# Caps and floor against constants in PSUM, WKV units in two halves, silu written into h_sh, and a new instruction order before the experts

## Chip, cores and metric

The kernel runs on 1 core of one Trainium2 chip. The metric is the device time of one execution in microseconds. The engines have separate in-order queues (TensorE = PE, VectorE = DVE, ScalarE = ACT, GpSimd = POOL, SyncE = SP, which issues the plain transfers) and meet only at semaphores.

## What is computed

Two layers on x (4 x 512 x 512), each a bidirectional WKV recurrence followed by a feed-forward part; `side` is k and v at once.

```python
ek = exp(min(k, 30)); ekv = ek * v
a = a * decay + ekv_t;  b = b * decay + ek_t        # scans over t, forward (nf, df) and backward (nb, db)
euk = exp(min(u + k, 30))
num = nf + nb - ekv + euk * v;  den = df + db - ek + euk
out = sigmoid(x) * (num / max(den, 1e-8)) * (0.8 + 0.2 * tf)
x = x + moe(out) + shared(out)      # layer 0: 64 experts, top 6, capacity 64; shared: silu(h Wg) * (h Wu) @ Wd, width 704
x = x + (silu(out2 Wg) * (out2 Wu)) @ Wd2           # layer 1, out2 from the WKV of layer 1, width 2048
```

All is fp32.

## The kernel before

**Units.** A unit is 128 channels of one batch row over all T = 512 steps, a tile of 128 x 512. Layer 0 has 16 (four batch rows b of four). Four units make `x0` of a batch row, kept in a ring of nine tiles (`passing`, `lasting`).

**First part (up to `idx_ready`).** For each unit: `cap_key` (DVE, L859, min(k, 30)), `exp_key` (ACT, L506), the key product `ekv` (POOL, L413), `den_scans` and `num_scans` (DVE, L876/L877 and L884/L885, forward and backward; decay is a PSUM column read along T), the sums of den (POOL, L415 and L418) and of num (L423, L426) with the bonus product `dv` between (L421), the gate (L429, times sigmoid(x)), `cap_bonus` (DVE, L865), `exp_bonus` (ACT), `floor_den` (DVE, L870), a first guess of 1/den as exp(-ln(den)) (ACT, L517 and L519) and `ratio` (DVE, L893, L895, L901), which refines it and writes x0. `unit_step` puts DVE's part in one order: den scans, ratio of the unit before, num scans, cap_key, floor, cap_bonus. `ek` and `eu` exist once, side tiles twice.

Around the units stand, once per batch row: router logits (PE, L1310), softmax, `probabilities`, `token_keys`, transposes of x0 to rows (`turn_rows`, `copy_row`) and of the keys (`turn_mask`, `copy_keys`), and the shared feed-forward: six `shared_gate_up(b, m)` (PE, L1323, the last half as wide), `shared_silu` (ACT, L558, PSUM to the one tile `silu_sh`), `shared_h` (DVE, L984, times the up half into `h_sh`), and four `shared_down_rows` (PE, L1335) with `shared_y` (ACT). Batch row 3's, and the down product of row 2, run later, between experts. `slot_rounds(n, ...)` on DVE finds each expert's top 64 tokens in three passes of eight rounds, and `idx_ready` (L1102) marks the finished slot table.

The order of every engine's queue in this part is written out by hand, call by call. An instruction that waits holds up all behind it on its engine. ACT loads a table when it changes between the exp/ln, sigmoid and silu functions.

**Experts.** 64 in turn: gather of token rows (POOL, indirect DMA), gate/up (PE, L1395), silu, product, transpose, down, scatter-add. Weights of experts 0 to 3 are loaded in the first part. Those of expert n+4 follow when expert n has read its own. The 16 WKV units of layer 1 run beside this on DVE and POOL, one per four experts.

**Last part.** Layer 1's feed-forward, three matmuls in a rounded format for one in fp32 (L1498, L1511).

## Time and profile before

| | |
|---|---|
| median of 3 runs | 1325.92 us (1323.94 to 1327.6) |
| profiled execution, its own time | 1323.89 us |
| its span, first to last instruction | 1322.1 us |
| PE busy | 1141.4 us (86%) |
| DVE busy | 743.4 us (56%) |
| ACT busy | 493.2 us (37%) |
| POOL busy | 434.6 us (33%) |
| HBM read, written | 230.57 MB, 28.05 MB |

Busy shares are means over stages with different limits, so they say little by themselves. The first part ends about 314 us after the start, the experts about 750. "Idle before" names the time an engine stood before an instruction and what ended it. L876 is line 876 of the kernel.

### The profile page before, as it was taken

The numbers are of one execution on the slowest core, as the hardware profiler recorded it, in microseconds if no ns is written. First come the engines' busy times: TensorE is split into PE (matmuls) and PEld (weight loads), VectorE is DVE, ScalarE is ACT, GpSimd is POOL, SyncE is SP. The second block draws the span as 40 slices with busy tenths as digits, with TensorE's granted clock in tenths as the row PEclk, the third lists the DMA queues.
The fourth block names the chain that finished last, engine by engine and source line by source line (L and its number), as shares of the span: only waits on it lengthen the run. The fifth ranks groups of instructions, "written<-read, shape, count | busy, mean of one in ns | idle before, by whom it ended". The sixth has DMA issues, their size and how long they took to land.

```text
span 1322.1 us, 15829 instructions
## 1 busy us (share of the span) xinstructions
PE 1141.4 (86%) x5237; PEld 726.1 (55%) x5237; DVE 743.4 (56%) x1034; ACT 493.2 (37%) x868; POOL 434.6 (33%) x309
## 2 busy tenths in 40 slices
PE   2762876797999989998888659999999999999997
PEld 1321333353444444444443348888888888888886
DVE  7975989875664555545555443345435543454432
ACT  4343335222333433333333243345334533453331
POOL 6762746301775766656665500000000000000000
PEclk9785978898999999999899869999999999999999
DMA  6731221022999999999999953221622262224220
GB/s 232 286 138 56 100 95 60 24 88 69 352 366 356 364 363 363 367 371 360 353 348 350 351 175 119 97 79 68 248 101 85 72 246 96 95 72 151 95 72 32
DMA packets 67258, 254.98 MB, mean 193 GB/s; under 512 B 8032, under 2 KB 16480, under 8 KB 58272
## 3 DMA queue, kind: packets, MB, share of 16 engines
q1 hardware_dynamic: 55424, 236.36, 49.3%
q0 software_dynamic: 11776, 17.83, 6.0%
q8 instruction: 38, 0.62, 0.2%
q14 instruction: 20, 0.16, 0.0%
HBM read 230.57 MB, written 28.05 MB: 196 GB/s over the span
## 4 chain that ended last, share of the span: by engine, by line
PE 49%; DMA 20%; DVE 17%; issue 4%; ACT 4%; POOL 4%; SPq 2%; POOLq 0%; DVEq 0%; ACTq 0%
PE bank L1498 27%; DMA gu_raw<-in_moe_gu 14%; PE bank L1511 12%; PE bank L1395 4%; DMA acc_even<-y_e,sidx_now 4%; PE bank L1335 2%; DVE wkv_tmp L859 2%; DVE wkv_tmp L865 1%; PE bank L1323 1%; DVE wkv_tmp L884 1%; DVE cond_sb L870 1%; DVE wkv_tmp L877 1%; DVE wkv_tmp L876 1%; DVE wkv_tmp L885 1%; DVE slot_key L1000 1%
## 5 line engine op out<-in xcount | busy, mean ns | idle before, releaser
L1498 PE MATMUL bank<-x1f_hi,dn_hi 128*128 128x512 f32 x512 | 200.8, 392 | 5.8 <-DVE x1f_lo L1213 3.2
L1395 PE MATMUL bank<-gu_raw,xs 128*64 128x352 f32 x1024 | 178.9, 495 | 30.1 <-DMA gu_raw<-in_moe_gu 29.3
L1498 PE MATMUL bank<-x1f_lo,dn_hi 128*128 128x512 f32 x512 | 199.9, 390 | 0.0
L1498 PE MATMUL bank<-x1f_hi,dn_lo 128*128 128x512 f32 x512 | 199.8, 390 | 0.0
L1187 DVE TENSOR_TENSOR gu_raw<-gu_raw,bank 128x512 f32<-128x512 f32 x64 | 44.0, 687 | 209.1 <-ACT gu_raw L763 209.1
L1395 PEld LDWEIGHTS bank<-gu_raw,xs 128*64 128x64 f32 x1024 | 72.3, 144 | 135.6 <-issue 90.3
L763 ACT ACTIVATE gu_raw<-bank 128x512 f32<-128x512 f32 x64 | 38.3, 598 | 259.5 <-PE bank L1498 259.5
L1498 PEld LDWEIGHTS bank<-x1f_hi,dn_hi 128*128 128x128 f32 x512 | 96.5, 189 | 28.5 <-ACT gu_raw L746 5.1
L1498 PEld LDWEIGHTS bank<-x1f_hi,dn_lo 128*128 128x128 f32 x512 | 96.5, 189 | 20.3
L1498 PEld LDWEIGHTS bank<-x1f_lo,dn_hi 128*128 128x128 f32 x512 | 96.5, 189 | 19.9
L1511 PE MATMUL bank<-x1f_hi,dn_hi 128*128 128x512 f32 x256 | 100.3, 392 | 0.2 <-DVE x1f_lo L1189 0.2
L1511 PE MATMUL bank<-x1f_hi,dn_lo 128*128 128x512 f32 x256 | 99.7, 389 | 0.0
L1511 PE MATMUL bank<-x1f_lo,dn_hi 128*128 128x512 f32 x256 | 99.6, 389 | 0.0
L1419 PE MATMUL bank<-dn_raw,hs 128*64 128x256 f32 (+1 forms) x768 | 97.2, 387 | 1.8 <-ACT hs L674 1.4
L1175 DVE TENSOR_TENSOR dn_lo<-dn_raw,dn_hi 128x1024 fp32r<-128x1024 f32 x64 | 78.3, 1224 | 31.5 <-ACT dn_hi L734 31.5
L1323 PE MATMUL bank<-passing,sgu 128*128 128x512 f32 x176 | 91.3, 665 | 1.3 <-DVE h_sh L984 1.3
L1132 DVE SCALAR_TENSOR_TENSOR h_e<-silu_e,w_odd,bank 64x352 f32<-64x352 f32 x32 | 18.6, 582 | 113.4 <-ACT silu_e L668 99.2
L680 ACT ACTIVATE y_e<-bank 128x256 f32<-128x256 f32 x64 | 24.4, 381 | 149.5 <-DMA acc_even<-y_e,sidx_now 76.5
L456 POOL DMA_INDIRECT acc_odd<-y_e,sidx_now x32 | 64.3, 2009 | 45.4 <-ACT sidx_now L681 39.6
L1189 DVE TENSOR_TENSOR x1f_lo<-gu_raw,x1f_hi 128x512 fp32r<-128x512 f32 x64 | 44.3, 692 | 59.3 <-ACT x1f_hi L769 59.3
L456 POOL DMA_INDIRECT acc_even<-y_e,sidx_now x32 | 50.8, 1589 | 70.0 <-ACT sidx_now L681 67.5
L734 ACT ACTIVATE dn_hi<-dn_raw 128x1024 fp32r<-128x1024 f32 x64 | 67.3, 1051 | 5.4 <-DMA dn_raw<-in_ffn_w 5.4
(156 smaller groups left out, 1963.0 us busy)
## 6 DMA issues: line engine op xcount, KB each, us to landing
gu_raw<-in_moe_gu SPq DMA_DIRECT2D x64, 1408.0 KB, 22.9
dn_raw<-in_ffn_w SPq DMA_DIRECT2D x64, 768.0 KB, 4.4
dn_raw<-in_moe_down SPq DMA_DIRECT2D x64, 512.0 KB, 21.7
dn_raw<-in_moe_tail SPq DMA_DIRECT2D x64, 192.0 KB, 23.2
side_sb<-in_side_u SPq DMA_DIRECT2D x32, 256.0 KB, 4.8
x_rows<-xrow SPq DMA_DIRECT2D x4, 1152.0 KB, 4.7
x_sb<-in_x_u SPq DMA_DIRECT2D x8, 512.0 KB, 4.0
acc_even<-y_sh SPq DMA_DIRECT2D x16, 256.0 KB, 4.3
```

What stands on the lines that cost most here:

```text
L456: pool.indirect_dma_start((acc_even, acc_odd)[s], bass.IndirectOffsetOnAxis(ap=sidx_now[:, s:s + 1], axis=0), y_e[:, s, :], None, compute_ ...
L734: act.activation(dn_hi[:, r % 2, 0:FGU], dn_raw[:, r, 0:FGU], ACT.Copy).then_inc(S["w_gu_hi_ready"], 1)
L763: act.activation(fsilu[r % 2], gate_bank[r % 2][:, :], ACT.Silu).then_inc(f_silu[r % 2], 1)
L859: V.tensor_scalar(ek, side_sb[:, unit % 2, :], EXP_CAP, None, ALU.min).then_inc(S["key_capped"], 1)
L1175: V.tensor_tensor(dn_lo[:, r % 2, 0:FGU], dn_raw[:, r, 0:FGU], dn_hi[:, r % 2, 0:FGU].bitcast(F32), ALU.subtract).then_inc(w_gu_lo[r], 1)
L1187: V.tensor_tensor(fh[r % 2], fsilu[r % 2], up_bank[r % 2][:, :], ALU.mult).then_inc(f_h[r % 2], 1)
L1189: V.tensor_tensor(fh_lo[r % 2], fh[r % 2], fh_hi[r % 2].bitcast(F32), ALU.subtract).then_inc(f_lo[r % 2], 1)
L1323: mm = pe.matmul(dst[:, :], sgu[:, j, (2 * m + side) * P:(2 * m + side + 1) * P], x0_of(b, j)[:, :], start=j == 0, stop=j == NJ - 1, skip_ ...
L1395: mm = pe.matmul(moe_bank[s][side * CAP:(side + 1) * CAP, 0:I], xs[:, s4, j, :], gu_raw[:, at:at + I], start=j == 0, stop=j == NJ - 1)
L1419: mm = pe.matmul(row_bank[s][side * CAP:(side + 1) * CAP, 0:HC], hs[0:rows, s, k * CAP:(k + 1) * CAP], dn_raw[0:rows, s4, at:at + HC], sta ...
L1498: mm = pe.matmul(dst[:, :], w[:, s, at:at + P], x[c % 2][:, j * T:(j + 1) * T], start=j == 0 and n == 0, stop=j == NJ - 1 and n == 2)
L1511: mm = pe.matmul(bank[ct][:, :], w[:, s, at:at + P], h[s], start=first and n == 0, stop=last and n == 2, skip_group_check=True)
```

## The change

- The two caps and the floor are done as tensor-with-tensor instructions whose second operand is a PSUM column (`cap_col`, `floor_col`, set once), in place of an immediate.
- `unit_step` is split into `den_half` (den scans, ratio of the unit before, cap_key of the next) and `num_half` (num scans, floor, cap_bonus of the next). `ek` exists twice (`ek_of`), the side tile three times (`side_of`). On POOL the gate of a unit moves behind the key product of the next.
- silu goes from PSUM into `h_sh`, and `shared_h` multiplies there; `silu_sh` is gone, and with it ACT's wait for the product of the tile before.
- `exp_key` is separated from `rest` (first guess and exp_bonus). The queues of all five engines get a new order. `shared_gate_up(2, 4)` moves behind `turn_slots` and `(2, 5)` behind expert 0.
- `sgu` is loaded in four pieces, and side tiles one unit further ahead. `mkey` shares `pexp`.

```diff
+        cap_col, floor_col = bank[0][:, NU:NU + 1], bank[0][:, NU + 1:NU + 2]
...
+        def side_of(unit):
+            return side_third if unit % 3 == 2 else side_sb[:, unit % 3, :]
+        def ek_of(unit):
+            return ek_odd if unit % 2 else ek
...
-                if unit + 2 < NU:
-                    load_early_side(unit + 2)
+                if unit + 3 < NU:
+                    load_early_side(unit + 3)
...
-            sp.dma_start(sgu[:, :, :], shared_gu).then_inc(S["sgu_in"], DMA)
+            load_early_side(2)
+            sp.dma_start(sgu[:, 0, :], shared_gu[:, 0, :]).then_inc(sgu_in[0], DMA)
             load_ahead(0)
+            sp.dma_start(sgu[:, 1, :], shared_gu[:, 1, :]).then_inc(sgu_in[1], DMA)
+            load_ahead(1)
+            for j in range(2, NJ):
+                sp.dma_start(sgu[:, j, :], shared_gu[:, j, :]).then_inc(sgu_in[j], DMA)
+            load_ahead(2)
...
-            for unit in range(2, 6):
+            for unit in range(3, 7):
                 load_ahead(unit)
-                load_gu(Expert(0, unit - 2), first=True)
-                load_dn(Expert(0, unit - 2), first=True)
-            load_ahead(6)
+                load_gu(Expert(0, unit - 3), first=True)
+                load_dn(Expert(0, unit - 3), first=True)
+            store_x0(0)
+            store_rows(0, 0)
+            load_ahead(7)
+            store_rows(0, 1)
+            load_ahead(8)
+            store_rows(0, 2)
             first_summand(0)
-            load_ahead(7)
+            load_ahead(9)
+            store_rows(0, 3)
             first_summand(1)
...
-            def early_unit(unit):
-                v = side_sb[:, unit % 2, :]
+            def key_product(unit):
                 pool.wait_ge(S["e_ready"], unit + 1)
                 if unit:
                     pool.wait_ge(S["scans_done"], unit)
-                pool.tensor_tensor(ekv[:, :], ek[:, :], v, ALU.mult).then_inc(S["ekv_ready"], 1)
+                pool.tensor_tensor(ekv[:, :], ek_of(unit)[:, :], side_of(unit)[:, :], ALU.mult).then_inc(S["ekv_ready"], 1)
...
+            def den_sum(unit):
...
+            def bonus_product(unit):
                 if unit:
                     pool.wait_ge(S["num_summed"], unit)
-                pool.tensor_tensor(dv[:, :], eu[:, :], v, ALU.mult).then_inc(S["dv_ready"], 1)
+                pool.wait_ge(S["bonus_ready"], unit + 1)
+                pool.tensor_tensor(dv[:, :], eu[:, :], side_of(unit)[:, :], ALU.mult).then_inc(S["dv_ready"], 1)
...
+            def num_sum(unit):
...
                 pool.tensor_tensor(num[:, :], num[:, :], dv[:, :], ALU.add).then_inc(S["num_summed"], 1)
+            def gated(unit):
                 pool.wait_ge(S["gate_ready"], unit // 2 + 1)
                 pool.wait_ge(S["num_summed"], unit + 1)
                 pool.tensor_tensor(num[:, :], num[:, :], x_sb[:, (unit // 2) % 2, unit % 2, :], ALU.mult).then_inc(S["numer_ready"], 1)
             pool.memset(y_sh[:, 0, :], 0.0).then_inc(S["zero_ready"], 1)
             for unit in range(NU):
-                early_unit(unit)
+                key_product(unit)
+                if unit:
+                    gated(unit - 1)
+                den_sum(unit)
+                bonus_product(unit)
+                num_sum(unit)
+            gated(NU - 1)
...
-                act.activation(ek[:, :], ek[:, :], ACT.Exp).then_inc(S["e_ready"], 1)
+                act.activation(ek_of(unit)[:, :], ek_of(unit)[:, :], ACT.Exp).then_inc(S["e_ready"], 1)
...
-            def ahead(unit):
-                exp_key(unit + 1)
+            def rest(unit):
                 first_guess(unit)
                 exp_bonus(unit + 1)
...
-                if b * SM + m:
-                    act.wait_ge(S["sh_h_ready"], b * SM + m)
-                act.activation(silu_sh[0:rows, :], gate_bank[m % 2][0:rows, :], ACT.Silu).then_inc(S["sh_silu_ready"], 1)
+                act.activation(h_sh[0:rows, m, :], gate_bank[m % 2][0:rows, :], ACT.Silu).then_inc(S["sh_silu_ready"], 1)
...
+            exp_key(1)
+            rest(0)
+            exp_key(2)
+            rest(1)
+            exp_key(3)
+            rest(2)
+            exp_key(4)
+            rest(3)
+            exp_key(5)
             gates(2)
             shared_silu(0, 0)
             shared_silu(0, 1)
...
-            ahead(4)
+            rest(4)
             softmax_exp(0)
-            ahead(5)
             copy_row(0, 0)
-            gates(3)
+            exp_key(6)
             shared_silu(0, 2)
             exp_tables()
             copy_row(0, 1)
-            ahead(6)
+            rest(5)
+            gates(3)
             shared_silu(0, 3)
             exp_tables()
             copy_row(0, 2)
-            ahead(7)
-            gates(4)
+            exp_key(7)
+            rest(6)
             shared_silu(0, 4)
             copy_row(0, 3)
+            shared_silu(0, 5)
+            gates(4)
+            exp_tables()
             copy_keys(0)
-            shared_silu(0, 5)
-            exp_tables()
-            ahead(8)
+            exp_key(8)
+            rest(7)
             shared_y(0, 0)
+            exp_key(9)
             shared_y(0, 1)
-            ahead(9)
+            rest(8)
+            shared_y(0, 2)
+            exp_key(10)
             softmax_exp(1)
-            shared_y(0, 2)
+            rest(9)
+            shared_y(0, 3)
             gates(5)
             exp_tables()
-            ahead(10)
-            shared_y(0, 3)
+            exp_key(11)
             shared_silu(1, 0)
             exp_tables()
-            ahead(11)
+            rest(10)
             copy_row(1, 0)
             gates(6)
             shared_silu(1, 1)
+            exp_tables()
             copy_row(1, 1)
+            exp_key(12)
             shared_silu(1, 2)
             exp_tables()
-            ahead(12)
             copy_row(1, 2)
+            rest(11)
             copy_keys(1)
             shared_silu(1, 3)
             exp_tables()
-            ahead(13)
-            softmax_exp(2)
+            exp_key(13)
+            rest(12)
             gates(7)
             shared_silu(1, 4)
+            exp_tables()
             copy_row(1, 3)
+            exp_key(14)
+            rest(13)
+            softmax_exp(2)
             shared_silu(1, 5)
             exp_tables()
...
+            rest(14)
+            for tt in range(1, 3):
                 shared_y(1, tt)
                 copy_row(2, tt)
             first_guess(NU - 1)
-            shared_y(1, TT - 1)
-            copy_row(2, TT - 1)
+            shared_y(1, 3)
+            copy_row(2, 3)
             copy_keys(2)
+            softmax_exp(3)
             shared_silu(2, 0)
...
             shared_silu(2, 1)
+            copy_keys(3)
             shared_silu(2, 2)
-            copy_keys(3)
-            for m in range(3, SM):
...
+                    if first and off == 0:
+                        shared_silu(2, SM - 1)
...
-                V.tensor_scalar(ek, side_sb[:, unit % 2, :], EXP_CAP, None, ALU.min).then_inc(S["key_capped"], 1)
+                vec.wait_ge(side_in[unit % 3], (unit // 3 + 1) * DMA)
+                if unit > 1:
+                    vec.wait_ge(S["scans_done"], unit - 1)
+                    vec.wait_ge(S["ekv_ready"], unit - 1)
+                V.tensor_tensor(ek_of(unit)[:, :], side_of(unit)[:, :], cap_col.to_broadcast([P, T]), ALU.min).then_inc(S["key_capped"], 1)
...
-                V.tensor_scalar(eu, side_sb[:, unit % 2, :], u_sb[:, unit:unit + 1], EXP_CAP, ALU.add, ALU.min).then_inc(S["bonus_capped"], 1)
+                    vec.wait_ge(S["den_ready"], unit)
+                V.scalar_tensor_tensor(out=eu, in0=side_of(unit)[:, :], scalar=u_sb[:, unit:unit + 1],
+                                       in1=cap_col.to_broadcast([P, T]), op0=ALU.add, op1=ALU.min).then_inc(S["bonus_capped"], 1)
...
-                V.tensor_scalar(den_inv, den[:, :], DEN_FLOOR, None, ALU.max).then_inc(S["den_floored"], 1)
...
+                V.tensor_tensor(den_inv, den[:, :], floor_col.to_broadcast([P, T]), ALU.max).then_inc(S["den_floored"], 1)
...
+            def den_half(unit):
+                vec.wait_ge(S["e_ready"], unit + 1)
                 if unit:
                     vec.wait_ge(S["den_floored"], unit)
-                den_scans(unit)
+                forward(unit, den, ek_of(unit), decay_first)
+                backward(unit, den_b, ek_of(unit), decay_first).then_inc(S["den_scanned"], 1)
                 if unit:
                     ratio(unit - 1)
-                    vec.wait_ge(S["wkv_ready"], unit)
-                num_scans(unit)
                 if unit + 1 < NU:
                     cap_key(unit + 1)
+            def num_half(unit):
+                vec.wait_ge(S["ekv_ready"], unit + 1)
+                if unit:
+                    vec.wait_ge(S["wkv_ready"], unit)
+                forward(unit, num, ekv, decay_first)
+                backward(unit, num_b, ekv, decay_first).then_inc(S["scans_done"], 1)
                 floor_den(unit)
                 if unit + 1 < NU:
                     cap_bonus(unit + 1)
...
-            unit_step(4)
+            den_half(4)
+            num_half(4)
             shared_h(0, 0)
             shared_h(0, 1)
             logit_max(0)
-            unit_step(5)
+            den_half(5)
+            num_half(5)
             shared_h(0, 2)
             probabilities(0)
-            unit_step(6)
+            den_half(6)
             shared_h(0, 3)
+            num_half(6)
             token_keys(0)
-            unit_step(7)
             shared_h(0, 4)
             shared_h(0, 5)
-            unit_step(8)
-            unit_step(9)
+            den_half(7)
+            num_half(7)
+            den_half(8)
+            num_half(8)
+            den_half(9)
             logit_max(1)
-            unit_step(10)
+            num_half(9)
             probabilities(1)
+            den_half(10)
+            num_half(10)
             shared_h(1, 0)
-            unit_step(11)
             token_keys(1)
+            den_half(11)
             shared_h(1, 1)
-            unit_step(12)
+            num_half(11)
+            den_half(12)
             shared_h(1, 2)
-            unit_step(13)
+            num_half(12)
             shared_h(1, 3)
+            den_half(13)
+            num_half(13)
+            shared_h(1, 4)
             logit_max(2)
             slot_rounds(0, 0, 3)
-            unit_step(14)
+            den_half(14)
+            shared_h(1, 5)
+            num_half(14)
             probabilities(2)
-            shared_h(1, 4)
-            shared_h(1, 5)
             token_keys(2)
-            unit_step(15)
-            slot_rounds(0, 3, 4)
+            den_half(15)
+            num_half(15)
+            slot_rounds(0, 3, 5)
             ratio(NU - 1)
-            slot_rounds(0, 4, 8)
+            slot_rounds(0, 5, 8)
             keep_best(0)
+            logit_max(3)
+            slot_rounds(1, 0, 3)
+            probabilities(3)
             shared_h(2, 0)
-            logit_max(3)
-            slot_rounds(1, 0, 2)
-            probabilities(3)
             token_keys(3)
+            slot_rounds(1, 3, 7)
             shared_h(2, 1)
-            slot_rounds(1, 2, 8)
+            slot_rounds(1, 7, 8)
             keep_best(1)
+            slot_rounds(2, 0, 4)
             shared_h(2, 2)
-            slot_rounds(2, 0, 5)
-            shared_h(2, 3)
-            slot_rounds(2, 5, 8)
+            slot_rounds(2, 4, 8)
...
+                    if first and off == 0:
+                        shared_h(2, SM - 1)
...
-            shared_h(2, 5)
+            shared_h(2, SM - 2)
...
+                pe.wait_ge(sgu_in[j], DMA)
...
+            shared_gate_up(0, 5)
             turn_mask(0)
-            shared_gate_up(0, 5)
...
             logits(1)
-            shared_down_rows(0, 2)
             shared_down_rows(0, 3)
             for m in range(3):
                 shared_gate_up(1, m)
                 turn_rows(1, m)
+            turn_mask(1)
             shared_gate_up(1, 3)
-            turn_mask(1)
+            turn_rows(1, 3)
+            shared_gate_up(1, 4)
             logits(2)
-            shared_gate_up(1, 4)
-            turn_rows(1, 3)
             shared_gate_up(1, 5)
             for tt in range(TT):
                 shared_down_rows(1, tt)
                 turn_rows(2, tt)
             turn_mask(2)
+            logits(3)
             shared_gate_up(2, 0)
-            for j in range(NJ):
-                logits(3, (j,))
             for tt in range(TT):
                 turn_rows(3, tt)
             shared_gate_up(2, 1)
+            turn_mask(3)
             shared_gate_up(2, 2)
-            turn_mask(3)
-            for m in range(3, SM):
-                shared_gate_up(2, m)
+            shared_gate_up(2, 3)
             turn_slots()
+            shared_gate_up(2, 4)
...
+                if off == 0:
+                    shared_gate_up(2, SM - 1)
```

## Rows read from the trace of the kernel before

**Rows 1.** Stretches: length, busy time (instructions) per engine, granted clock, DMA share, GB/s.

```profile
8.90:313.90 305.00, 208.10 (x573) 100.12 (x573) 257.45 (x363) 113.15 (x177) 150.83 (x112) 0.85 0.31 112
326.00:740.00 414.00, 378.29 (x2191) 175.61 (x2191) 224.12 (x329) 153.95 (x352) 265.24 (x180) 0.97 1.04 358
```

**Rows 2.** Timeline, DVE, end of the first part: start, duration, instruction.

```profile
313.94 0.28 DVE L1102 SCALAR_TENSOR_TENSOR sidx<-empty_f,scol,tok_h 128x64 f32<-128x64 f32 x1
...
318.83 0.28 DVE L1117 SCALAR_TENSOR_TENSOR wsel<-iota_e,pair_e,xg 128x64 f32<-128x64 f32 x1 [3.69 <-DMA xg<-x_rows,gidx_now]
```

**Rows 3.** Waits of DVE, 8 to 314 us: total, times, longest.

```profile
DVE h_sh L984 <- ACT silu_sh L558: 31.8, 8, 7.3
DVE cond_sb L893 <- ACT bank L519: 4.7, 1, 4.7
DVE wkv_tmp L876 <- ACT wkv_tmp L506: 2.4, 2, 1.6
DVE nmax L933 <- PE bank L1310: 2.2, 1, 2.2
```

**Rows 4.** Timeline, DVE, one unit (40.6 to 52 us).

```profile
40.57 1.21 DVE L876 TENSOR_TENSOR_SCAN wkv_tmp<-bank,wkv_tmp 128x512 f32<-128x512 f32 x1
...
42.81 0.65 DVE L893 TENSOR_TENSOR cond_sb<-cond_sb,bank 128x512 f32<-128x512 f32 x1
...
44.30 0.75 DVE L901 SCALAR_TENSOR_TENSOR passing<-wkv_tmp,neg_scale,cond_sb 128x512 f32<-128x512 f32 x1
45.09 1.22 DVE L884 TENSOR_TENSOR_SCAN wkv_tmp<-bank,wkv_tmp 128x512 f32<-128x512 f32 x1
46.23 1.19 DVE L885 TENSOR_TENSOR_SCAN wkv_tmp<-wkv_tmp,bank 128x511 f32<-128x511 f32 x1
47.53 1.52 DVE L859 TENSOR_SCALAR wkv_tmp<-side_sb 128x512 f32<-128x512 f32 x1
48.97 1.49 DVE L870 TENSOR_SCALAR cond_sb<-wkv_tmp 128x512 f32<-128x512 f32 x1
50.38 1.49 DVE L865 TENSOR_SCALAR wkv_tmp<-side_sb,u_sb 128x512 f32<-128x512 f32 x1
51.78 1.21 DVE L876 TENSOR_TENSOR_SCAN wkv_tmp<-bank,wkv_tmp 128x512 f32<-128x512 f32 x1
```

**Rows 5.** Timeline, DVE, the first cap, with POOL idle.

```profile
5.63 0.43 DVE L859 TENSOR_SCALAR wkv_tmp<-side_sb 128x512 f32<-128x512 f32 x1 [0.15 <-issue]
```

**Rows 6.** Timeline, POOL, the same unit.

```profile
42.97 1.27 POOL L415 TENSOR_TENSOR wkv_tmp<-wkv_tmp 128x512 f32<-128x512 f32 x1 [1.19 <-DVE wkv_tmp L877]
44.38 1.80 POOL L418 TENSOR_TENSOR wkv_tmp<-wkv_tmp 128x512 f32<-128x512 f32 x1
...
50.31 1.27 POOL L429 TENSOR_TENSOR wkv_tmp<-wkv_tmp,x_sb 128x512 f32<-128x512 f32 x1
51.54 1.45 POOL L413 TENSOR_TENSOR wkv_tmp<-wkv_tmp,side_sb 128x512 f32<-128x512 f32 x1
```

**Rows 7.** Timeline, 20 to 22 us: L901 on DVE, L415 on POOL.

```profile
20.75 1.86 DVE L901 SCALAR_TENSOR_TENSOR passing<-wkv_tmp,neg_scale,cond_sb 128x512 f32<-128x512 f32 x1
...
20.80 1.26 POOL L415 TENSOR_TENSOR wkv_tmp<-wkv_tmp 128x512 f32<-128x512 f32 x1
```

**Rows 8.** Groups of DVE by shape, 8 to 314 us: busy, mean ns, idle before.

```profile
L901 DVE SCALAR_TENSOR_TENSOR lasting<-wkv_tmp,neg_scale,cond_sb 128x512 f32<-128x512 f32 x8 | 8.2, 1026 | 1.1
...
L901 DVE SCALAR_TENSOR_TENSOR passing<-wkv_tmp,neg_scale,cond_sb 128x512 f32<-128x512 f32 x8 | 7.1, 890 | 1.1
```

**Rows 9.** Timeline, PE: gate/up pairs of the last batch, first two experts.

```profile
293.35 13.90 PE L1323 MATMUL bank<-passing,sgu 128*128 128x512 f32 x32
308.19 3.70 PE L1323 MATMUL bank<-passing,sgu 128*128 128x512 f32 x8 [0.94 <-DVE h_sh L984]
...
320.82 4.96 PE L1395 MATMUL bank<-gu_raw,xs 128*64 128x352 f32 x16 [0.80 <-issue]
...
326.76 2.59 PE L1395 MATMUL bank<-gu_raw,xs 128*64 128x352 f32 x16
```

More of the change, by code:

```diff
@@ L224, in load_early_side @@
             def load_early_side(unit):
-                load_side(unit, unit % 2, unit - 1 if unit > 1 else None)
+                if unit > 2:
+                    sp.wait_ge(S["dv_ready"], unit - 2)
+                sp.dma_start(side_of(unit)[:, :], side_u[unit]).then_inc(side_in[unit % 3], DMA)
             def load_x(pair):
@@ L574, in _ @@
             exp_tables()
-            for unit in range(3):
-                ahead(unit)
-            ahead(3)
+            exp_key(1)
[7 more added lines that the diff above has]
+            exp_key(5)
             gates(2)
@@ L624, in _ @@
             exp_tables()
-            ahead(13)
-            softmax_exp(2)
+            exp_key(13)
+            rest(12)
             gates(7)
             shared_silu(1, 4)
+            exp_tables()
             copy_row(1, 3)
+            exp_key(14)
+            rest(13)
+            softmax_exp(2)
             shared_silu(1, 5)
             exp_tables()
-            ahead(14)
-            for tt in range(TT - 1):
+            exp_key(15)
+            shared_y(1, 0)
+            copy_row(2, 0)
+            rest(14)
+            for tt in range(1, 3):
                 shared_y(1, tt)
@@ L645, in _ @@
             shared_silu(2, 1)
+            copy_keys(3)
             shared_silu(2, 2)
-            copy_keys(3)
-            for m in range(3, SM):
+            for m in range(3, SM - 1):
                 shared_silu(2, m)
@@ L684, in late_silu @@
                 act.wait_ge(S["sh_gu_done"], (B - 1) * SM + m + 1)
-                act.wait_ge(S["sh_h_ready"], (B - 1) * SM + m)
-                act.activation(silu_sh[0:rows, :], bank[6][0:rows, :], ACT.Silu).then_inc(S["sh_silu_ready"], 1)
+                act.activation(h_sh[0:rows, m, :] if isinstance(m, int) else h_sh[0:rows, bass.ds(m, 1), :], bank[6][0:rows, :], ACT.Silu).then_inc(S["sh_silu_ready"], 1)
             def late_out(n, tt):
@@ L915, in wkv_scans @@
                 vec.wait_ge(S["wkv_ready"], unit)
-                den_scans(unit, decay)
-                num_scans(unit, decay)
+                vec.wait_ge(S["e_ready"], unit + 1)
+                forward(unit, den, ek, decay)
+                backward(unit, den_b, ek, decay).then_inc(S["den_scanned"], 1)
+                vec.wait_ge(S["ekv_ready"], unit + 1)
+                forward(unit, num, ekv, decay)
+                backward(unit, num_b, ekv, decay).then_inc(S["scans_done"], 1)
             def wkv_ratio(unit, scale_at, dst):
@@ L983, in shared_h @@
                 vec.wait_ge(S["sh_silu_ready"], b * SM + m + 1)
-                V.tensor_tensor(h_sh[0:rows, m, :], silu_sh[0:rows, :], up, ALU.mult).then_inc(S["sh_h_ready"], 1)
+                V.tensor_tensor(h_sh[0:rows, m, :], h_sh[0:rows, m, :], up, ALU.mult).then_inc(S["sh_h_ready"], 1)
             PASS_AT = (keys[:, 2 * CAP:], keys[0:E, :], keys[0:E, CAP:])
@@ L1034, in _ @@
             for unit in range(4):
-                unit_step(unit)
+                den_half(unit)
+                num_half(unit)
             vec.wait_ge(S["const_in"], N_CONST * DMA)
-            unit_step(4)
+            den_half(4)
+            num_half(4)
             shared_h(0, 0)
@@ L1109, in late_h @@
                 vec.wait_ge(S["sh_silu_ready"], (B - 1) * SM + m + 1)
-                V.tensor_tensor(dst, silu_sh[0:rows, :], up, ALU.mult).then_inc(S["sh_h_ready"], 1)
+                V.tensor_tensor(dst, dst, up, ALU.mult).then_inc(S["sh_h_ready"], 1)
             def slot_weights(e, following=True):
@@ L1133, in hidden, with group @@
                                        in1=moe_bank[e.slot2][CAP:P, 0:I], op0=ALU.mult, op1=ALU.mult).then_inc(S["h_ready"], 1)
-            def group(i, unit, base=0, last=False, late=None):
+            def group(i, unit, base=0, first=False, last=False, late=None):
                 use = unit + -NU
@@ L1145, in group @@
                     if off == 0:
-                        wkv_clamp(unit, side_sb[:, 0, :], side_in[0], use + NU // 2)
+                        wkv_clamp(unit, side_sb[:, 0, :], side_in[0], use + (NU + 2) // 3)
                     elif off == 1:
@@ L1157, in _ @@
             LAST = E // 4 - 1
-            group(0, NU)
+            group(0, NU, first=True)
             with vec.Fori(1, TT + 1) as i:
@@ L1263, in _ @@
             pe.wait_ge(S["const_in"], N_CONST * DMA)
-            pe.wait_ge(S["sgu_in"], DMA)
             def tokens(e, first=False):
@@ L1346, in _ @@
             turn_rows(0, 3)
+            shared_gate_up(0, 5)
             turn_mask(0)
-            shared_gate_up(0, 5)
             pe.wait_ge(S["sdn_in"], 2 * DMA)
-            shared_down_rows(0, 0)
-            shared_down_rows(0, 1)
+            for tt in range(3):
+                shared_down_rows(0, tt)
             logits(1)
-            shared_down_rows(0, 2)
             shared_down_rows(0, 3)
@@ L1388, in gate_up @@
                     pe.wait_ge(S["pexp_ready"], B)
-                    pe.wait_ge(S["sh_h_ready"], 3 * SM)
+                    if e.off:
+                        pe.wait_ge(S["sh_h_ready"], 3 * SM - 1)
                 else:
```

52 lines of the change are left out of this document (18 added, 34 removed).

## The prediction

> **What bounds the kernel now.** I read the profile from the outside in. The stretches [rows 1] come first: in 326 to 740 us (the experts) the DMA share is 1.04, so that stretch lasts as long as its transfers; the feed-forward part behind it runs on TensorE. The change touches neither. It is about the part before, up to `idx_ready`, the slot table without which no expert token can be gathered. There PE, ACT and POOL each have much idle time, and DVE, which writes the last thing needed (L1102, end 314.2 [rows 2]), is busy 257.4 of 305 us. So I take the first part as DVE's: its work from start to start plus its waits.
>
> The waits of DVE [rows 3] are 31.8 + 4.7 + 2.4 + 2.2 = 41.1 us, of which 1.6 lie before its first scan at 8.9 (the window of [rows 1]). So 39.5 are waits and 305.3 - 39.5 = 265.8 us are work from start to start. Nearly all waits are for `silu_sh`.
>
> The work is best seen in one unit [rows 4]: 40.57 to 51.78, 11.21 us in which DVE waits for no other engine. Two caps and a floor (L859, L870, L865) take 1.44 + 1.41 + 1.40 = 4.25 of it, though L859 alone took 0.43 [rows 5]. POOL runs back to back meanwhile [rows 6]: the three read and write SBUF alone, and the last begins 0.07 after POOL's L429 and ends 0.29 after it. L893, with one operand in PSUM, takes 0.65 beside the same POOL work. L901, with two SBUF inputs, is held too: 1.86 in [rows 7], where POOL's L415 began beside it, against 0.75 in [rows 4].
>
> **Caps and floor.** Each gets a second tensor from PSUM (a column read 512 times) in place of an immediate. No row has min or max against a repeated PSUM column; the scan L876 reads such a column [rows 4]. Bounds: 0.43 (as fast as it is alone) and 1.52 (nothing gained). The nearest row is L893. A record overlaps the next by 0.08 (L859 is 1.52 long, its follower starts 1.44 later), so 0.65 to 0.70 cost 0.62 where nothing is waited for. I take 0.62.
>
> Alone in the machine the old form is the faster one: 0.43 against 0.65, 46 times, is 10 us lost. The Trainium skill ("VectorE: DVE Perf Modes", Why PSUM operands drop a tier) says just this, that any PSUM operand takes fp32 work out of the form that does two elements a cycle; by that rule alone the change would cost 10 us. The Trainium skill ("SBUF — State Buffer", Who interferes with whom) also says that an instruction in that form takes GpSimd's port pair or waits for it. The 1.5 beside POOL and the 0.43 without it [rows 4, 5] agree, so I go by the second.
>
> **A unit of DVE work.** A further 0.16 goes: L859 starts 1.30 after L885 since it waits for the scans, where L885 starts 1.14 after L884 [rows 4]; with two `ek` buffers, and `floor_den` behind the scans, nothing waits there. New unit: 11.21 - 4.25 - 0.16 + 3 x 0.62 = 8.66. For units 1 to 14 that is 14 x 2.55 = 35.7. Unit 0 saves 1.8 (two of its three meet POOL, 2 x 0.8, and 0.16). L901's 16 records hold 15.3 - 16 x 0.75 = 3.3 of being held [rows 8], which I count anew below. One shared product (0.6) moves behind `idx_ready`. Work: 265.8 - 35.7 - 1.8 - 3.3 - 0.6 = 224.4.
>
> **POOL becomes its equal.** Its seven instructions a unit start 1.23 apart, or 1.41 where one reads what the last wrote [rows 6]: 44.38 to 50.31 is 5.93 for four of them, 0.54 of it one held by L901. Seven are 5 x 1.23 + 2 x 1.41 = 9.0 us, more than 8.66. The new order is: two sums of num (2.64), key product (1.23), gate (1.23), then the den sums. DVE's L901 waits for the gate, 5.2 us after the last scan; its own queue (floor, cap, two scans, two steps of the reciprocal: 0.6 + 0.6 + 2.3 + 1.5, less an overlap) has it ready at 4.9. And POOL goes straight on to the den sum, as it went on to L415 in [rows 7]. So L901 is held until 6.4 and ends at 6.9. Cap (0.6) and two scans (2.3) follow: 9.9 per unit where DVE has nothing but units. That is 1.25 over 8.66, in units 2, 3, 4, 8, 9 and 12: 7.5. In units where DVE has other work too, POOL is ahead and its den sum starts at the end of the backward scan; L901 comes at that sum's end, 0.08 before POOL's next, and wins (44.30 against 44.38 [rows 4, 6]). So small a lead is lost at times: two losses of 1.1, 2.2.
>
> **The waits.** I step the queues with these durations and those of [rows 9]: 7.0 for a gate/up pair (13.90 for two), 3.7 for the last. Silu now goes into `h_sh`, so ACT no longer waits for the product of the tile before. What is left on DVE:
> - unit 1: the first bonus cap waits for POOL's `dv` (1.1), then gate and port (1.8): 2.9.
> - h(0,0) and h(0,1): PE needs some 5.0 and 6.5 after x0 of unit 3 (about 52; an estimate: 3.7 for its eight records with the logits ahead, clock low): 1.4 + 1.0.
> - h(0,2) to h(1,2): silu is done 1 to 8 us ahead, since each product stands in the middle of a unit or behind routing. Nothing.
> - unit 13: exp_key(13) stands behind silu(1,3), whose matmuls come late and cold after the mask turn: 1.4.
> - ratio(15): floor at about 198, ln and exp by 199, wanted at 201. Nothing; it cost 4.7 [rows 3].
> - key copies before the second and third top-64 pass: 0.7 each.
> - logits(3) now precede gate/up (2,0), so the 2.2 of L933 and the wait for h(2,0) go.
>
> Together 2.9 + 2.4 + 1.4 + 1.4 = 8.1, with the 7.5 above 15.6.
>
> `idx_ready`: 8.9 + 224.4 + 2.2 + 15.6 = 251.1, against 314.2: 63.1 earlier. PE is busy 208 of 305 us now [rows 1] and nearly full in the new part; that is B below. The SP queue is clear: a third side buffer is asked for a unit ahead, and `sgu` comes in four pieces, pieces 2 and 3 issued about 30 and wanted at 42 and 52. SP stands before `store_rows(0, 0)` until about 98, with side 9 issued before it and side 10 wanted at 112.
>
> **Behind idx_ready.** Gate/up (2,4), 7.0 of PE, now falls while the gather is in flight (4.9 from L1102 to L1117 [rows 2]): the tokens turn up to 3 late, but expert 0 then runs warm, 2.6 and not 4.96 [rows 9]: nothing. Gate/up (2,5), 3.7, stands between experts 0 and 1, so expert 1, its release of the next weight load, and the exps behind silu(2,5) come about 4 late. The weight queue is full from there on (share 1.04 [rows 1]) and makes none of it good: +4. If the queue never runs empty there, it is nothing.
>
> **Sum.** 63.1 - 4 = 59.1 less. The profiled run is 1323.9 (span 1322.1); the median of the runs is 1325.9. So 1264.8 and 1266.8; I say 1267.
>
> **Rivals.**
> - A. Forecast: two equal engines, 9.9 us in a bare unit. 1255 to 1278. Chance 0.52.
> - B. Waits come back: PE nearly full, and a silu that waits for it holds up the `exp_key` behind it. For it: [rows 3], 31.8 by one such queue. If half of the old 39.5 stays beyond my 15.6, +20: 1287. Against: no silu in my stepping is late by more than 1.4. 0.24.
> - C. DVE packs with no port loss and no wait: 8.9 + 224.4 = 233.3, 17.8 better: 1249. For it: the loss hangs on hundredths. 0.10.
> - D. The change does not do what it says: min against a PSUM column still waits for POOL. Units stay near 11.2, only the waits go: 1267 + 35.7 - 7.5 = 1295. Against: L893 is never held. 0.08.
> - E. Slower: nine silus stand ahead of a later exp_key; if each passes its full pair (7.0) on to DVE, 63 us: 1330. It decides only at nine of nine (59.1 / 7.0 = 8.4). Against: in my stepping PE is ahead of ACT in the first six. 0.03, and 0.01 that it stops within 0.3% of before (4 us, about what a measurement of this kernel can tell). The last 0.02 is spread.
>
> With C's end and B's the range is 1249 to 1291; A's own is 1255 to 1278. Faster 0.95, same 0.02, slower 0.03.
>
> **What would show it.** L1102 near 251. Caps and floor 0.62 to 0.70 in every unit. In bare units (2 to 4) a period of 9.9, L901 at 1.8, POOL idle under 1 us. DVE's waits for silu 5 us or less in place of 31.8. The stretch of the experts as long as before. It is wrong if L859 is still above 1, if L876 waits for ACT's exp in many units, or if the weight stretch grows by more than 6.

## The result and the profile after

The changed kernel takes 1272.5 us (median of 4, 1270.4 to 1273.7) against 1326.1 of the kernel before on the same chip: ratio 0.9595, 95% interval 0.9577 to 0.9614. The forecast was 1267, with 1249 to 1291 as its range. The profiled execution took 1272.3, span 1270.4.

First the stretches of the changed kernel (length; busy time of PE, PEld, DVE, ACT, POOL; granted clock; DMA share; GB/s), from DVE's first scan to the slot index, and of the experts, begun as far behind the index as in [rows 1]:

```profile
8.90:259.50 250.60, 197.96 (x551) 97.46 (x552) 232.07 (x363) 112.76 (x177) 148.05 (x112) 0.89 0.38 137
271.30:685.30 414.00, 379.13 (x2191) 175.83 (x2189) 224.38 (x328) 150.42 (x346) 262.56 (x178) 0.98 1.04 356
```

The second line is that of [rows 1] again: all of the gain lies in the first part. DVE is busy there for 93% of the time (84% before). Its timeline shows the slot index:

```profile
259.19 0.28 DVE L1172 SCALAR_TENSOR_TENSOR sidx<-empty_f,scol,onehot 128x64 f32<-128x64 f32 x1
```

It ends at 259.5, where [rows 2] have 314.2: 54.7 earlier, and 8.4 later than the forecast's 251.1. From there to the end it is 1270.4 - 259.5 = 1010.9, against 1322.1 - 314.2 = 1007.9: 3.0 longer, where I had 4. One unit of DVE, the counterpart of [rows 4]:

```profile
42.11 1.21 DVE L927 TENSOR_TENSOR_SCAN wkv_tmp<-bank,wkv_tmp 128x512 f32<-128x512 f32 x1
43.24 1.18 DVE L930 TENSOR_TENSOR_SCAN wkv_tmp<-wkv_tmp,bank 128x511 f32<-128x511 f32 x1
44.35 0.65 DVE L924 TENSOR_TENSOR cond_sb<-wkv_tmp,bank 128x512 f32<-128x512 f32 x1
44.93 0.73 DVE L918 SCALAR_TENSOR_TENSOR wkv_tmp<-side_sb,u_sb,bank 128x512 f32<-128x512 f32 x1
45.59 1.21 DVE L927 TENSOR_TENSOR_SCAN wkv_tmp<-bank,wkv_tmp 128x512 f32<-128x512 f32 x1
...
47.83 0.65 DVE L938 TENSOR_TENSOR cond_sb<-cond_sb,bank 128x512 f32<-128x512 f32 x1
48.52 0.69 DVE L940 SCALAR_TENSOR_TENSOR cond_sb<-cond_sb,bank 128x512 f32<-128x512 f32 x1
49.68 1.73 DVE L946 SCALAR_TENSOR_TENSOR lasting<-wkv_tmp,neg_scale,cond_sb 128x512 f32<-128x512 f32 x1 [0.47 <-POOL wkv_tmp L455]
51.34 0.67 DVE L911 TENSOR_TENSOR ek_odd<-side_third,bank 128x512 f32<-128x512 f32 x1
51.94 1.21 DVE L927 TENSOR_TENSOR_SCAN wkv_tmp<-bank,wkv_tmp 128x512 f32<-128x512 f32 x1
```

L911, L918 and L924 are the two caps and the floor, now 0.65 to 0.75 each in every unit, and L946 is the ratio's last step. The unit is 51.94 - 42.11 = 9.83 long (11.21 before; forecast 9.9). POOL meanwhile, against [rows 6]:

```profile
44.51 1.27 POOL L446 TENSOR_TENSOR wkv_tmp<-wkv_tmp 128x512 f32<-128x512 f32 x1 [0.56 <-DVE wkv_tmp L930]
...
48.38 1.26 POOL L455 TENSOR_TENSOR wkv_tmp<-wkv_tmp,x_sb 128x512 f32<-128x512 f32 x1
49.61 1.26 POOL L431 TENSOR_TENSOR wkv_tmp<-wkv_tmp 128x512 f32<-128x512 f32 x1
51.01 1.53 POOL L434 TENSOR_TENSOR wkv_tmp<-wkv_tmp 128x512 f32<-128x512 f32 x1
```

POOL idles 0.56 in a unit. L946 starts at 49.68, when the gate (L455) is done and the density sum (L431, 49.61) has begun, and lasts until 51.41, beyond that sum's end; L434 is then held in turn. DVE's waits (total, times, longest) from 8 to 262 us, against [rows 3]:

```profile
DVE h_sh L1033 <- ACT h_sh L587: 4.1, 4, 1.5
DVE passing L946 <- POOL wkv_tmp L455: 3.3, 6, 0.8
DVE nmax L982 <- PE bank L1381: 3.1, 1, 3.1
DVE wkv_tmp L927 <- ACT wkv_tmp L538: 1.4, 1, 1.4
DVE wkv_tmp L927 <- ACT ek_odd L538: 1.3, 1, 1.3
DVE slot_key L1049 <- ACT keys L582: 0.7, 1, 0.7
DVE wkv_tmp L918 <- POOL wkv_tmp L441: 0.5, 1, 0.5
```

The waits for silu, 31.8 us before, are down to 4.1. DVE's groups by shape (busy, mean ns, idle before) show what I had not priced:

```profile
L997 DVE TENSOR_SCALAR xrow<-pexp,prec 128x64 f32<-128x64 f32 x16 | 12.0, 810 | 0.4
L946 DVE SCALAR_TENSOR_TENSOR passing<-wkv_tmp,neg_scale,cond_sb 128x512 f32<-128x512 f32 x8 | 11.9, 1483 | 3.5 <-POOL wkv_tmp L455 3.3
...
L1017 DVE TENSOR_TENSOR onehot<-iota_e,top_f 128x768 f32<-128x768 f32 x8 | 9.9, 1241 | 0.2
...
L946 DVE SCALAR_TENSOR_TENSOR lasting<-wkv_tmp,neg_scale,cond_sb 128x512 f32<-128x512 f32 x8 | 7.0, 874 | 1.3 <-POOL wkv_tmp L455 0.5
```

and the same two lines of routing in the kernel before:

```profile
L968 DVE TENSOR_TENSOR onehot<-iota_e,top_f 128x768 f32<-128x768 f32 x8 | 8.7, 1088 | 0.2
...
L948 DVE TENSOR_SCALAR xrow<-pexp,prec 128x64 f32<-128x64 f32 x16 | 3.7, 293 | 0.4
```

L997, the scaling of the softmax, is the same sixteen small instructions as L948, untouched by the change, and takes 12.0 us in place of 3.7. The timelines of the changed kernel, DVE and then POOL, show why:

```profile
68.85 3.47 DVE L997 TENSOR_SCALAR xrow<-pexp,prec 128x64 f32<-128x64 f32 x4
...
225.25 0.74 DVE L997 TENSOR_SCALAR xrow<-pexp,prec 128x64 f32<-128x64 f32 x4
```

```profile
68.39 1.27 POOL L449 TENSOR_TENSOR wkv_tmp<-wkv_tmp 128x512 f32<-128x512 f32 x1
69.62 1.26 POOL L426 TENSOR_TENSOR wkv_tmp<-wkv_tmp,side_sb 128x512 f32<-128x512 f32 x1
70.85 1.26 POOL L455 TENSOR_TENSOR wkv_tmp<-wkv_tmp,x_sb 128x512 f32<-128x512 f32 x1
```

Four of them take 0.74 with POOL idle (at 225.25) and 3.47 beside three POOL instructions. In the new order three of the four groups stand in the middle of a unit, where POOL works. Before, three of the four stood in a pause of POOL and took 0.74 each, and the fourth took 1.47. What makes them wait is called "the port" below: the access to SBUF for which, by the prediction, VectorE and GpSimd contend.

### The profile page after: what moved, and what is told of

It is laid out like the page before. It is cut to its first block, busy times and chain, and to the rows that moved or that the text cites. A ratio compares the mean times of both kernels' runs of the same rounds, so it can differ in the third digit from the quotient of the medians.

```text
span 1270.4 us, 15843 instructions
## 1 busy us (share of the span) xinstructions
PE 1137.4 (90%) x5237; PEld 726.5 (57%) x5237; DVE 720.0 (57%) x1036; ACT 493.7 (39%) x870; POOL 432.0 (34%) x309
## 4 chain that ended last, share of the span: by engine, by line
PE 40%; DMA 10%; ACT 2%; issue 2%; POOL 2%; DVE 1%; SPq 0%; DVEq 0%; POOLq 0%; ACTq 0%
PE bank L1570 28%; PE bank L1583 12%; DMA side_sb<-in_side_u 7%; DMA acc_odd<-y_e,sidx_now 2%; DMA acc_even<-y_e,sidx_now 1%; ACT L789 1%; ACT gu_raw L795 1%; POOL wkv_tmp L407 1%; DMA wkv_tmp<-acc_odd 1%; ACT gu_raw L789 0%; ACT wkv_tmp L703 0%; POOL acc_even L488 0%; POOL acc_odd L488 0%; DVE wkv_tmp L956 0%; DVE gu_raw L1293 0%
## 5 line engine op out<-in xcount | busy, mean ns | idle before, releaser
L1465 PE MATMUL bank<-gu_raw,xs 128*64 128x352 f32 x1024 | 173.5, 483 | 29.5 <-DMA gu_raw<-in_moe_gu 28.7
```

Of the source, the lines that this page charges most:

```text
L1465: mm = pe.matmul(moe_bank[s][side * CAP:(side + 1) * CAP, 0:I], xs[:, s4, j, :], gu_raw[:, at:at + I], start=j == 0, stop=j == NJ - 1)
```

## The experiments

All ran beside the kernel before (medians 1325.3 to 1329.4 in three groups). "Index" is the end of the slot index in the profiled run, 259.5 in the changed kernel.

**The order alone.** The caps and the floor of the changed kernel take immediates again; L911 and L918 likewise:

```diff
-V.tensor_tensor(den_inv, den[:, :], floor_col.to_broadcast([P, T]), ALU.max)
+V.tensor_scalar(den_inv, den[:, :], DEN_FLOOR, None, ALU.max)
```

> The new order, with the two caps and the floor taken back to immediates. Port theory (they wait for POOL, the order does the rest): the three take about 1.5 each again, a bare unit goes from 9.83 to 11.5 or more, all units together give back 30 to 36 us, so about 1305. Rival (the gain is the order's alone, the constants are neutral): within 5 us of the changed kernel's 1272. Rival by the form that does two elements a cycle: faster than 1272 by up to 10.

1292.7 us (about 1305 was expected), ratio 0.9755 (0.9718 to 0.9791), index 273.7. Its DVE and POOL:

```profile
43.54 1.48 DVE L911 TENSOR_SCALAR wkv_tmp<-side_sb 128x512 f32<-128x512 f32 x1
...
47.19 0.39 DVE L923 TENSOR_SCALAR cond_sb<-wkv_tmp 128x512 f32<-128x512 f32 x1
47.50 1.48 DVE L918 TENSOR_SCALAR wkv_tmp<-side_sb,u_sb 128x512 f32<-128x512 f32 x1
```

```profile
47.34 1.36 POOL L446 TENSOR_TENSOR wkv_tmp<-wkv_tmp 128x512 f32<-128x512 f32 x1 [1.19 <-DVE wkv_tmp L929]
```

The caps wait as before, but the floor meets an idle POOL and takes 0.39, so a unit is 10.7 and not the 11.5 expected. The new order is worth 40.5 us of the index by itself, the constants on top of it 14.2 (in the medians 33.8 and 20.2; the profiled execution was the fastest of its four, 5.1 below their median, so the shares by index are rough). DVE's wait for silu, and its scaling of the softmax:

```profile
DVE h_sh L1032 <- ACT h_sh L587: 1.0, 1, 1.0
```

```profile
L996 DVE TENSOR_SCALAR xrow<-pexp,prec 128x64 f32<-128x64 f32 x16 | 11.0, 750 | 0.4
```

The order alone takes the waits for silu away, and the order alone also puts the scaling beside POOL (11.0 for 3.7).

**The constants alone**, in the kernel before (order and silu untouched; the bonus cap and the floor are changed likewise):

```diff
-V.tensor_scalar(ek, side_sb[:, unit % 2, :], EXP_CAP, None, ALU.min)
+V.tensor_tensor(ek, side_sb[:, unit % 2, :], cap_col.to_broadcast([P, T]), ALU.min)
```

> The kernel before, with only the three instructions changed to the PSUM column. Port theory: caps and floor 0.65 to 0.75, the unit falls from 11.2 to about 9.3 (POOL next: 9.0 and one hold of 0.5), so about 1.9 x 14 = 27 us earlier, and the waits for silu (31.8 us) stay or grow somewhat: about 1299 to 1305. Rival (constants only pay with the halves): no more than 10 us faster than 1326. If both this and the order alone gain, the sum of the two gains against the 54 of both together shows whether they overlap.

1294.7 us (1299 to 1305 was expected), ratio 0.9770 (0.9732 to 0.9808), index 282.4: 31.8 earlier than before. The unit is 9.6 long, shorter than the 9.83 of the changed kernel, and most of the wait for silu has stayed:

```profile
42.63 0.69 DVE L862 TENSOR_TENSOR wkv_tmp<-side_sb,bank 128x512 f32<-128x512 f32 x1
43.24 0.68 DVE L874 TENSOR_TENSOR cond_sb<-wkv_tmp,bank 128x512 f32<-128x512 f32 x1
43.98 0.75 DVE L868 SCALAR_TENSOR_TENSOR wkv_tmp<-side_sb,u_sb,bank 128x512 f32<-128x512 f32 x1
```

```profile
DVE h_sh L988 <- ACT silu_sh L559: 29.0, 8, 7.2
```

Alone the halves bring 40.5 and 31.8, together 54.7 and not 72.3. Most of the missing 17.6 is the floor. In the kernel before it waits for POOL in 15 units, 1.41 from start to start, and either half takes this wait away: it costs 0.31 with the order alone, 0.60 to 0.74 with the constants alone and 0.58 with both. So some 1.0 a unit is counted in both gains, 14 to 15 us in all (an estimate from these rows). Two waits add to it. With both halves DVE waits 3.8 for POOL's gate, with either alone never; and the waits for silu, 31.8 before, fall by 30.8 and by 2.8 alone, but by 27.7 together. Routing is no part of it, as the order alone has the cost too (11.0). The three make more than 17.6; smaller terms that run the other way were not summed up.

**The scaling of the softmax off the port.** A second input from PSUM, with a min that changes no value:

```diff
-V.tensor_scalar(xrow[:, tt, C:XR], pexp[:, tt, :], prec[:, tt:tt + 1], None, ALU.mult)
+V.scalar_tensor_tensor(out=xrow[:, tt, C:XR], in0=pexp[:, tt, :], scalar=prec[:, tt:tt + 1],
+                       in1=cap_col.to_broadcast([P, E]), op0=ALU.mult, op1=ALU.min)
```

> The changed kernel, with the scaling of the softmax (L997, 16 small instructions from SBUF to SBUF) taken as a product followed by a min with the PSUM column of 30, which changes no value. In the changed kernel these took 12.0 us against 3.7 before, in three of four groups 3.5 to 3.9 for four. Theory: they wait for POOL each in turn, and this is the term my forecast missed. Then each takes 0.25 to 0.3, the end of the first part comes 8 us earlier, 1264. Rival: the time is lost to late exps or the softmax and comes back as a wait: within 2 us of 1272.

1265.8 us, ratio 0.9540 (0.9511 to 0.9569), index 254.1. The counterpart of the line at 68.85:

```profile
69.72 0.86 DVE L997 SCALAR_TENSOR_TENSOR xrow<-pexp,prec,bank 128x64 f32<-128x64 f32 x4
```

All sixteen take 3.4 us in place of 12.0, and 5.4 of these 8.6 reach the index (8 was expected). Of the other 3.2, L946 takes 1.1 more, as it is held in one more unit, and the waits for silu grow by 0.7. The intervals of the two ratios, with it and without, don't overlap. The port is thus shown as the cause of the missed term.

**The ratio through PSUM.** The refined reciprocal is written to the seed's bank, so that L946 has one SBUF input:

```diff
-V.scalar_tensor_tensor(out=den_inv, in0=den_inv, scalar=2.0, in1=seed[:, :],
+V.scalar_tensor_tensor(out=seed[:, :], in0=den_inv, scalar=2.0, in1=seed[:, :],
...
-                                       in1=den_inv, op0=ALU.mult, op1=ALU.mult)
+                                       in1=seed[:, :], op0=ALU.mult, op1=ALU.mult)
```

> The changed kernel, with the refined reciprocal written to the PSUM tile seed in place of SBUF, so that the last step of ratio reads one operand in SBUF, not two. Theory of the collision: L946 drops from 1.73 to 0.75 in units 1 to 4, 8, 9 and 12, POOL's L434 from 1.54 to 1.26 and everywhere from 1.8, a bare unit falls from 9.83 to about 9.0 (POOL's own seven), the end of the first part comes 5 to 7 us earlier, about 1266. Rival (L946 is late only by the gate, and 1.73 is a wait that stays): no change.

1269.6 us (about 1266 was expected), ratio 0.9574 (0.9536 to 0.9612), index 255.0. L946 on DVE, then POOL with two starts of L431 a unit apart:

```profile
38.01 0.75 DVE L946 SCALAR_TENSOR_TENSOR passing<-wkv_tmp,neg_scale,bank 128x512 f32<-128x512 f32 x1 [0.60 <-POOL wkv_tmp L455]
```

```profile
37.93 1.27 POOL L431 TENSOR_TENSOR wkv_tmp<-wkv_tmp 128x512 f32<-128x512 f32 x1
39.34 1.27 POOL L434 TENSOR_TENSOR wkv_tmp<-wkv_tmp 128x512 f32<-128x512 f32 x1
...
46.89 1.27 POOL L431 TENSOR_TENSOR wkv_tmp<-wkv_tmp 128x512 f32<-128x512 f32 x1
```

46.89 - 37.93 = 8.96, with POOL never idle: its seven instructions are now the unit, at the 9.0 that the prediction worked out. L946 takes 0.75 in every unit. The index is 4.5 earlier; the intervals of the two times overlap, so this gain is read from the trace.

**Silu waits for the product again.**

```diff
 act.wait_ge(S["sh_gu_done"], b * SM + m + 1)
+if b * SM + m:
+    act.wait_ge(S["sh_h_ready"], b * SM + m)
```

> The changed kernel with one wait put back: a silu starts only when the product of the tile before it is done, as in the kernel before. Theory: the 29.0 us for which VectorE waited for silus before came from the order of its queue (the product stood right behind what the silu waited for), not from the shared buffer. In the new order 14 of the 16 silus start later than the end of the product before them (68.05 + 0.68 against 74.46, 79.00 + 0.68 against 85.60), so the restored wait binds only where two silus stand together (86.57 against the product at 89.47). Expected: +1 to +5 us, 1274 to 1277, the products' waits 5 to 8 us in place of 4.1. Rival, the buffer was what counted: the waits come back to 20 us and more, 1290 and above.

1276.5 us (1270.2 to 1278.4), ratio 0.9621 (0.9588 to 0.9655), index 260.1, DVE's wait for silu 4.8 in place of 4.1. So nearly all of the 27.7 us of waits that the change took away (31.8 - 4.1) went by where the products stand in the queue. A gain by the silu's own buffer doesn't show: the intervals of the ratios overlap, and three kernels whose queues up to the index are the same (the changed one twice, and the next one below) have their index at 259.5, 258.7 and 260.7.

**The last tile behind expert 1** in place of expert 0, on PE, ACT and DVE:

```diff
-if off == 0:
+if off == 1:
     shared_gate_up(2, SM - 1)
```

> The changed kernel with the last gate and up tile of the third token block (its eight matmuls of 3.60 us, silu and product) put behind expert 1 in place of expert 0. Theory: of the 3 us that the part behind the slot index got longer, most is this work that stands in TensorE's queue ahead of expert 1 and delays its matmuls (270.90 + 3.60, expert 1 at 274.43) and the freeing of its weight buffer. Expected: the distance from the slot index to the end falls from 1010.9 to 1007 to 1009, the time to 1268 to 1271. Rival: TensorE has slack there, or the work delays expert 2 just as much in its new place, and the time stays within 1 us of 1272.5.

1267.9 us (1264.1 to 1275.8), ratio 0.9578 (0.9539 to 0.9616), index 260.7, and 1006.2 behind it. PE:

```profile
272.04 2.59 PE L1465 MATMUL bank<-gu_raw,xs 128*64 128x352 f32 x16
...
274.88 3.70 PE L1394 MATMUL bank<-passing,sgu 128*128 128x512 f32 x8
278.51 2.59 PE L1465 MATMUL bank<-gu_raw,xs 128*64 128x352 f32 x16
```

Expert 1 begins 11.3 us behind the index (15.0 in the changed kernel, 12.5 before the change), expert 2, with the tile ahead of it in either place, 17.8 in both (15.4 before). In the profile the part behind is 4.7 shorter, but its length varies (below), and the interval covers no change.

**The key's cap ahead of the ratio.**

```diff
-if unit:
-    ratio(unit - 1)
 if unit + 1 < NU:
     cap_key(unit + 1)
+if unit:
+    ratio(unit - 1)
```

> The changed kernel with the key's cap put ahead of the ratio's three steps in VectorE's queue. Theory: in a bare unit VectorE is held by GpSimd twice, for the gate's product (0.48 us) and by the port in the ratio's last step (1.73 in place of 0.75); the cap, which writes from PSUM constants and takes 0.67 beside GpSimd, gives the ratio's steps another 0.7 us of distance. Expected: the bare unit falls from 9.83 to 9.2 to 9.6, the slot index 2 to 4 us earlier, 1268 to 1271. Rival: the key's product of GpSimd, which waits for the cap's exponential and for the scans, keeps the unit at 9.8 or starts earlier and meets the ratio in another step; then the time stays within 1.5 us of 1272.5, or the ratio's steps cost more than 8.2 + 8.2 us in all.

1270.7 us, ratio 0.9591 (0.9558 to 0.9624), index 260.1. A bare unit falls to 9.43, but the index stays within what it varies by. The groups show where part of the gain goes:

```profile
L946 DVE SCALAR_TENSOR_TENSOR passing<-wkv_tmp,neg_scale,cond_sb 128x512 f32<-128x512 f32 x8 | 11.8, 1480 | 1.1 <-POOL wkv_tmp L455 0.2
...
L946 DVE SCALAR_TENSOR_TENSOR lasting<-wkv_tmp,neg_scale,cond_sb 128x512 f32<-128x512 f32 x8 | 9.2, 1144 | 1.0
```

The waits for the gate shrink by 3.6, but L946 is held for 2.1 us more, in units where it had won. On POOL L441 takes 1.39 and 1.54 on the mean in place of 1.27, and L434 1.43 in place of 1.65. As the rival had it, the time stays (1.7 below the changed kernel in the medians, with intervals that overlap).

**Together.** First the scaling, the ratio through PSUM and the cap ahead of the ratio; then these with the last tile moved; then the first two alone, and the changed kernel once more.

> The changed kernel with the softmax scaled against a PSUM constant (-5.6 us in the slot index when alone), the refined reciprocal written to PSUM (-4.7 alone), and the key's cap ahead of the ratio. Theory: the first works in the three routings, the second in the bare units, so they add: the slot index at 259.5 - 10.3 = 249, and the cap adds nothing more, as with the reciprocal in PSUM GpSimd's seven operations of 8.96 us are back to back and bound the bare unit. Expected: 1261 to 1264, bare unit 8.9 to 9.0, scaling 3.4 us, ratio's last step 0.75 in every unit. Rival: both gains were the same slack, and the sum is no better than the scaling alone, 1265 to 1267.

> The three edits together (1255.7 us alone) and the last gate and up tile behind expert 1 (which alone brought 1272.5 to 1267.9). Theory: the part ahead of the slot index and the part behind it are separate, so the gain of 4.6 adds: 1250 to 1253, the slot index at 244 to 245.5, 1008 to 1011 behind it in place of 1013.7. Rival: the part behind the index varies by some us from execution to execution (1010.9 to 1016.3 in the kernels that don't touch it), the 4.6 was of that kind, and the time is 1254 to 1257.

> The softmax scaled against the constant and the refined reciprocal in PSUM, without the cap ahead of the ratio. The three together put the slot index at 244.5, 15.2 us earlier than in the changed kernel, where the two alone add up to 10.3. Theory: these two add as they are, the index comes at 249 and the time at 1260 to 1262; the cap is worth 5 us more once the ratio no longer waits for the port, because it fills VectorE's wait for the gate's product (0.60 us in the bare unit). Rival: the two are worth more together than apart, as each shortens a stretch that the other left waiting, and the index comes at 245 to 246, the time at 1256 to 1258.

> The changed kernel as it is, once more, on the chip of the two others, for what its part behind the slot index varies by. Expected: 1270 to 1275, the index at 259.5, 1010 to 1016 behind it.

| kernel | us, median | ratio (interval) | index | behind it |
|---|---|---|---|---|
| changed, again | 1270.1 | 0.9560 (0.9535 to 0.9586) | 258.7 | 1010.7 |
| scaling and ratio | 1256.8 | 0.9479 (0.9447 to 0.9511) | 247.9 | 1006.7 |
| and cap ahead | 1255.7 | 0.9471 (0.9441 to 0.9501) | 244.5 | 1013.7 |
| and last tile later | 1254.1 | 0.9448 (0.9419 to 0.9478) | 244.7 | 1000.8 |

Scaling and ratio bring 11.6 of the index together, 5.4 + 4.5 apart: they add, and what is over is within what the index varies by. Expected were 249 and 1260 to 1262; the index 247.9 lies between this and the rival's 245 to 246, and the time 1256.8 is the rival's. The cap then brings 3.3 of the index, where alone it brought nothing, since L946 no longer pays when it meets POOL: my expectation that it adds nothing (249, 1261 to 1264) was wrong for the index, and in the time its gain doesn't show.

The length behind the index runs from 1000.8 to 1016.3 over these kernels, also where the edit touches nothing there (1016.3 with silu's wait, 1015.8 with the cap moved). The profiled executions of those two and of "and cap ahead" were the slowest of their six, that of the last row the fastest (1247.4). So single profiles can't price the last tile, as the rival had it. The intervals of the last three kernels overlap. All three are below the changed kernel by more than the intervals: by 13 to 16 us in the medians of the table, 0.8 to 1.1% by the ratios ("and cap ahead" ran on another chip than the other three).

## Why the prediction was right, and its missed term

Point by point, in the order of its steps.

- **Bound.** DVE's work and waits set the first part: right; the expert stretch is unchanged.
- **Caps and floor** at 0.62 from start to start: measured 0.60, 0.66 and 0.58, together 1.84 for my 1.86. That the port, and not speed, decides is shown from both sides: constants alone -31.8 in the old order, and the floor at 0.39 as soon as POOL is idle. The rule of the Trainium skill that I went by ("SBUF — State Buffer", Who interferes with whom) agrees with these rows.
- **Bare unit** 9.9: 9.83, with L946 at 1.73 as foreseen. The two lost races (2.2) did not happen in this trace: outside unit 1 and the six bare units L946 is always 0.75. That was luck. In the run with the last tile behind expert 1, whose queues up to the index are the same, one of them was lost. The same instruction here and there:

```profile
182.15 0.75 DVE L946 SCALAR_TENSOR_TENSOR lasting<-wkv_tmp,neg_scale,cond_sb 128x512 f32<-128x512 f32 x1
```

```profile
182.64 1.85 DVE L946 SCALAR_TENSOR_TENSOR lasting<-wkv_tmp,neg_scale,cond_sb 128x512 f32<-128x512 f32 x1
```

- **Failed: "Work", 224.4.** I took all work outside the units at its old length. Routing was moved beside POOL, and its own instructions touch the port too: L997 +8.3, L1017 +1.2. The same section of the Trainium skill names tensor_scalar and work with two SBUF inputs; the scaling run shows it for L997 (12.0 to 3.4), and no run tests it for L1017. I had applied it to the lines of the diff alone.
- **Failed: "logits(3) ... so the 2.2 of L933 and the wait for h(2,0) go".** The prediction put both waits at nothing and gave the logits no time of their own. PE stood idle for `lasting` first, then ran their 32 matmuls in 7.1 us at a granted clock of 0.50 (the lower of its two levels, 1.2 GHz), and the gate/up pair behind them in 9.4 (clock 0.76) where the stepping had 7.0:

```profile
212.13 7.09 PE L1381 MATMUL bank<-gate_sb,lasting 128*128 128x64 f32 x32 [2.18 <-DVE lasting L946]
219.00 9.39 PE L1394 MATMUL bank<-passing,sgu 128*128 128x512 f32 x16
```

  DVE waits 3.1 for the logits, and 1.3 for h(2,0) at 229.06.
- **Other waits.** h(0,0) and h(0,1) 1.5 + 0.75 (2.4), unit 13 1.3 (1.4), key copies 0.7 once (1.4), unit 1 2.3 (0.54 for `dv`, 0.79 for the gate, 0.98 for the port; 2.9), one of 0.55 at h(1,3) that I did not have.
- **The index** is 8.4 late: 8.3 + 1.2 + 3.1 + 1.3 = 13.9, less the races 2.2, unit 1 0.6, the key copies 0.7 and the bare units 6 x 0.07 = 0.4, makes 10.0; the remaining -1.6 is spread over many steps and was not traced.
- **Behind the index** +3.0 for +4. That part varies by more, so the size is not confirmed. Of its mechanism the trace shows that expert 0 runs in 2.59, and that experts 1 and 2 begin 2.4 later behind the index than before, where I had about 4; what this costs at the end no run shows.
- **Rivals.** B's price (+20) and E did not come, as silus were late by 1.5 at most. C fell on the bare units, which came out as in A. D fell: no cap is above 0.75. The range's upper end, 1291, stands in the prediction without its working: B gives 1287. A held, 5.5 us above its centre and inside 1255 to 1278, by two failed steps partly paid for by races that were not lost, which was luck.
